# A macaron layer on eight cores: LoRA products of 32 rows, and the first FFN's norm and statistics in column halves

### Which function is being tuned?

```python
eff_W = W + lora_B @ lora_A                          # 512 x 512, rank 32
column_norm = sqrt(sum(eff_W * eff_W, axis=1))
def ffn(x): return (x @ W.T + x @ lora_A.T @ lora_B.T) / column_norm * magnitude
x = x + 0.5 * ffn(layernorm(x))                      # the change is here
x = x + attention(layernorm(x))                      # gated linear + sliding window, 32 heads, 8 KV heads
x = x + 0.5 * ffn(layernorm(x))
```

### What was edited?

The LoRA factors come as one tensor of 64 rows (rows 0 to 31 for chunks 0 and 2, rows 32 to 63 for chunks 1 and 3, B twice), so the padding with zeros goes, and each product contracts 32 rows instead of 128. The own transposes stand behind all four products, with three idle products after them. The squares of chunks 0 and 1, added on GpSimd, are summed in two column halves ahead of the fourth FFN product; those of chunks 2 and 3, added on VectorE in halves, after the past transposes. The fourth chunk, its squares, Ln, Exp, the product with the inverse norm, the addition and the statistics run in column halves.

```diff
-        lora_sb = sb("lora_sb", [P, 2, HID])
+        lora_sb = sb("lora_sb", [2 * R, 2 * P + HID])
...
-        sum_bank = state_bank
+        sum_bank = (state_bank, score_bank)
...
-            def sum_squares():
-
-                pe.wait_ge(squares_added, 1)
-                pe.matmul(sum_bank[:, :], ones[:, :], effsq[0], start=True, stop=True).then_inc(norm_summed, 1)
+            def sum_first_squares():
+
+                pe.wait_ge(two_added, 1)
+                pe.wait_ge(eff_made, 2)
+                for half in range(2):
+                    cols = slice(half * HID // 2, (half + 1) * HID // 2)
+                    pe.matmul(sum_bank[half][:, cols], ones[:, :], effsq[0][:, cols], start=True, stop=False)
+
+            def sum_last_squares(half):
+
+                cols = slice(half * HID // 2, (half + 1) * HID // 2)
+                pe.wait_ge(squares_added, half + 1)
+                pe.matmul(sum_bank[half][:, cols], ones[:, :], effsq[2][:, cols], start=False, stop=True)\
+                  .then_inc(norm_summed, 1)
...
             pe.wait_ge(lora_in, 16)
-            pe.wait_ge(lora_padded, 2)
             for k in range(KT):
-                if k == KT // 2:
-                    pe.wait_ge(x_in[OWN], 16)
-                    turn_norm(0, OWN)
-                pe.matmul(lora_bank[k][:, :], lora_sb[:, 0, k * P:(k + 1) * P], lora_sb[:, 1, :], start=True, stop=True)\
+                rows = slice(k % 2 * R, (k % 2 + 1) * R)
+                chunk = slice(k // 2 * P, (k // 2 + 1) * P)
+                pe.matmul(lora_bank[k][:, :], lora_sb[rows, chunk], lora_sb[rows, 2 * P:], start=True, stop=True)\
                   .then_inc(lora_made, 1)
+            pe.wait_ge(x_in[OWN], 16)
+            turn_norm(0, OWN)
+            keep_warm(3, norm_bank[PAST])
             ffn(0, OWN, (0, 1, 2))
+            sum_first_squares()
+            ffn(0, OWN, (3,))
             turn_norm(0, PAST)
-            sum_squares()
-            ffn(0, OWN, (3,))
+            for half in range(2):
+                sum_last_squares(half)
             ffn(0, PAST)
...
-            act.dma_start(lora_sb[0:R, :, :], lora).then_inc(lora_in, 16)
+            act.dma_start(lora_sb[:, :], lora).then_inc(lora_in, 16)
...
             for k in range(KT):
-                if k == KT // 2:
+                if k == 0:
                     copy_norm(0, OWN)
                 if k == KT - 1:
                     find_rstd(0, PAST)
+                    continue
                 act.wait_ge(eff_made, k + 1)
                 act.activation(effsq[k], effT[:, k, :], ACT.Square).then_inc(squared, 1)
+            for half in range(2):
+                cols = slice(half * HID // 2, (half + 1) * HID // 2)
+                act.wait_ge(eff_made, KT + half)
+                act.activation(effsq[KT - 1][:, cols], effT[:, KT - 1, cols], ACT.Square).then_inc(squared, 1)
             copy_norm(0, PAST)
-            act.wait_ge(norm_summed, 1)
-            act.activation(inv_norm, sum_bank[:, :], ACT.Ln, scale=4.0).then_inc(log_made, 1)
-            act.wait_ge(log_made, 1)
-            act.activation(inv_norm, inv_norm, ACT.Exp, scale=-0.5).then_inc(inverted, 1)
+            for half in range(2):
+                cols = slice(half * HID // 2, (half + 1) * HID // 2)
+                act.wait_ge(norm_summed, half + 1)
+                act.activation(inv_norm[:, cols], sum_bank[half][:, cols], ACT.Ln, scale=4.0).then_inc(log_made, 1)
+                act.wait_ge(log_made, half + 1)
+                act.activation(inv_norm[:, cols], inv_norm[:, cols], ACT.Exp, scale=-0.5).then_inc(inverted, 1)
...
                 dve.wait_ge(ffn_weighed, 1)
-                dve.wait_ge(inverted, 1)
-                dve.tensor_tensor(y, y, inv_norm, ALU.mult).then_inc(ffn_scaled, 1)
-                dve.wait_ge(ffn_scaled, 1)
-                dve.tensor_tensor(x[:, OWN, :], y, x[:, OWN, :], ALU.add).then_inc(ffn_added, 1)
+                for half in range(2):
+                    cols = slice(half * HID // 2, (half + 1) * HID // 2)
+                    dve.wait_ge(inverted, half + 1)
+                    dve.tensor_tensor(y[:, cols], y[:, cols], inv_norm[:, cols], ALU.mult).then_inc(ffn_scaled, 1)
+                    dve.wait_ge(ffn_scaled, half + 1)
+                    dve.tensor_tensor(x[:, OWN, cols], y[:, cols], x[:, OWN, cols], ALU.add).then_inc(ffn_added, 1)
+
+            def own_statistics():
+
+                for half in range(2):
+                    cols = slice(half * HID // 2, (half + 1) * HID // 2)
+                    dve.wait_ge(ffn_added, half + 1)
+                    dve.bn_stats(half_stat[:, half, :], x[:, OWN, cols]).then_inc(stats_made[1], 1)
+                dve.wait_ge(stats_made[1], 2)
+                dve.bn_aggr(meanvar[:, OWN, :], half_stat[:, :, :]).then_inc(aggregated[1], 1)
...
             def add_squares():
 
-                dve.wait_ge(three_added, 2)
-                dve.wait_ge(squared, KT)
-                dve.tensor_tensor(effsq[0], effsq[0], effsq[3], ALU.add).then_inc(squares_added, 1)
-
-            dve.memset(lora_sb[R:2 * R, :, :], 0.0).then_inc(lora_padded, 1)
+                for half in range(2):
+                    cols = slice(half * HID // 2, (half + 1) * HID // 2)
+                    dve.wait_ge(squared, KT + half)
+                    dve.tensor_tensor(effsq[2][:, cols], effsq[2][:, cols], effsq[3][:, cols], ALU.add)\
+                       .then_inc(squares_added, 1)
+
             statistics(0, OWN)
             normalise(0, OWN)
             make_eff(0)
             make_eff(1)
             make_eff(2)
             statistics(0, PAST)
-            make_eff(3)
+            make_last_eff()
             normalise(0, PAST)
             add_squares()
             weigh_ffn_own()
             add_ffn_own()
-            statistics(1, OWN)
+            own_statistics()
             normalise(1, OWN)
...
-            pool.wait_ge(eps_set, 1)
-            pool.memset(lora_sb[2 * R:P, :, :], 0.0).then_inc(lora_padded, 1)
...
-            for k in (1, 2):
-                pool.wait_ge(squared, k + 1)
-                if k == 2:
-                    pool.wait_ge(three_added, 1)
-                pool.tensor_tensor(effsq[0], effsq[0], effsq[k], ALU.add).then_inc(three_added, 1)
+            pool.wait_ge(squared, 2)
+            pool.tensor_tensor(effsq[0], effsq[0], effsq[1], ALU.add).then_inc(two_added, 1)
```

More of the change, by code:

```diff
@@ L98, in layer_program @@
         rstd = sb("rstd", [P, HALVES])
+        half_stat = sb("half_stat", [P, 2, 6])
         wq_raw = [sb(f"wq_raw{i}", [P, KT, QW]) for i in range(QBUF)]
@@ L167, in layer_program @@
             sem("tables_in"), sem("lora_in"), sem("mag_in"), sems("fw_in", KT))
-        lora_padded, squares_added, eps_set, eff_scaled, out_copied = (
-            sem(s) for s in ("lora_padded", "squares_added", "eps_set", "eff_scaled", "out_copied"))
+        squares_added, eps_set, eff_scaled, out_copied = (
+            sem(s) for s in ("squares_added", "eps_set", "eff_scaled", "out_copied"))
         eff_summed, col_summed, eff_centred = sem("eff_summed"), sem("col_summed"), sem("eff_centred")
-        three_added = sem("three_added")
+        two_added = sem("two_added")
         x_summed, out_half_made = sem("x_summed"), sem("out_half_made")
@@ L281, in ffn @@
                     if t == OWN:
-                        pe.wait_ge(eff_made, k + 1)
+                        pe.wait_ge(eff_made, k + 1 + k // (KT - 1))
                     mm = pe.matmul(ffn_bank[t][:, :], xT[:, k, t, :], effT[:, k, :], start=k == 0, stop=k == KT - 1)
@@ L318, in project_q @@
                     pe.wait_ge(xT_made[1], parts[0] // (KT // 2) + 1)
-                    pe.wait_ge(ffn_added, 1)
+                    pe.wait_ge(ffn_added, 2)
                 else:
@@ L332, in project_kv @@
                 if u == 0:
-                    pe.wait_ge(ffn_added, 2)
+                    pe.wait_ge(ffn_added, 3)
                 else:
@@ L728, in statistics @@
                 elif r == 1:
-                    dve.wait_ge(ffn_added, tile_count(r, t))
-                    dve.wait_ge(xn_made[0], tile_count(0, t))
+                    dve.wait_ge(ffn_added, 3)
+                    dve.wait_ge(xn_made[0], 2)
                 else:
@@ L735, in statistics @@
                 dve.bn_stats(stat[:, t, :], source).then_inc(stats_made[r], 1)
-                dve.wait_ge(stats_made[r], n)
+                dve.wait_ge(stats_made[r], n + (r == 1))
                 dve.bn_aggr(meanvar[:, t, :], stat[:, t, :]).then_inc(aggregated[r], 1)
@@ L771, in add_ffn_past @@
                 dve.tensor_tensor(y, y, colscale[:, :], ALU.mult).then_inc(ffn_scaled, 1)
-                dve.wait_ge(ffn_scaled, 2)
+                dve.wait_ge(ffn_scaled, 3)
                 dve.tensor_tensor(x[:, PAST, :], y, x[:, PAST, :], ALU.add).then_inc(ffn_added, 1)
@@ L778, in make_eff, with make_last_eff @@
```

(30 more changed lines are left out.)

### What does the profiler show before the change?

The page is one execution under the profiler, slowest core; times in us unless marked ns, Lnnn a source line. Parts: engine busy times, 40 slices in busy tenths (PEclk is TensorE's granted clock), DMA queues, the critical chain, the costliest instruction groups (busy, mean ns, idle before and its releaser), DMA issues.

```text
span 150.3 us, 2584 instructions; the slowest of 8 cores (149.5 to 150.3 us)
## 1 busy us (share of the span) xinstructions
PE 145.1 (97%) x716; PEld 107.8 (72%) x716; DVE 101.7 (68%) x322; ACT 98.3 (65%) x345; POOL 81.7 (54%) x83
## 2 busy tenths in 40 slices
PE   7999979999999999999999999999999999999992
PEld 7744336668578678957877887689768987776971
DVE  2375776354989598597969927991898497257832
ACT  3165232579966976997696779677967788763130
POOL 3033300363677785877777666665677568576100
PEclk9999999999999999999999999999999999999999
DMA  4999999488970595198079629304300520000002
GB/s 106 225 183 227 295 356 349 198 222 288 282 322 7 198 297 207 35 338 323 9 218 225 259 96 301 161 4 140 144 0 0 185 98 0 0 0 2 4 0 70
DMA packets 4958, 23.96 MB, mean 159 GB/s; under 512 B 560, under 2 KB 816, under 8 KB 2896
## 3 DMA queue, kind: packets, MB, share of 16 engines
q1 hardware_dynamic: 4896, 23.66, 50.5%
q10 hardware_dynamic: 48, 0.13, 0.3%
HBM read 23.53 MB, written 0.26 MB: 158 GB/s over the span
## 4 chain that ended last, share of the span: by engine, by line
PE 91%; DVE 5%; issue 1%; ACT 1%; POOL 0%; DVEq 0%; POOLq 0%
PE bank L342 18%; PE bank L327 17%; PE bank L444 5%; PE bank L483 5%; PE bank L410 5%; PE bank L479 5%; PE bank L363 4%; PE bank L365 4%; PE bank L295 4%; PE bank L469 3%; PE bank L306 3%; PE bank L524 2%; PE bank L283 2%; PE bank L392 2%; PE bank L417 2%; PE bank L459 1%
## 5 line engine op out<-in xcount | busy, mean ns | idle before, releaser
L1017 POOL TENSOR_TENSOR wo_lo<-wo_raw,wo_hi 128x512 fp32r<-128x512 f32 x32 | 40.4, 1276 | 11.8 <-ACT wo_hi L556 11.6
L327 PE MATMUL bank<-wq_raw,xT 128*128 128x512 f32 x64 | 30.2, 596 | 0.2
L342 PE MATMUL bank<-wkv_raw,xT 128*128 128x256 f32 x128 | 30.1, 379 | 0.0
L342 PEld LDWEIGHTS bank<-wkv_raw,xT 128*128 128x128 f32 x128 | 23.5, 190 | 3.2 <-issue 0.5
L556 ACT ACTIVATE wo_hi<-wo_raw 128x512 fp32r<-128x512 f32 x32 | 20.3, 639 | 0.0
L907 DVE CUSTOM_DVE_ANT_0 sc<-bank,cst 128x128 f32<-128x128 f32 x32 | 7.4, 287 | 18.0 <-PE bank L410 18.0
L995 POOL TENSOR_TENSOR rc_q<-rc_q,rs_q 128x512 f32<-128x512 f32 x8 | 12.9, 1607 | 11.6 <-DVE rs_q L825 11.6
L327 PEld LDWEIGHTS bank<-wq_raw,xT 128*128 128x128 f32 x64 | 11.0, 190 | 8.9 <-issue 8.5
L692 ACT ACTIVATE sc<-sc,scmin 128x128 f32<-128x128 f32 x32 | 12.5, 403 | 1.7 <-DVE scmin L907 1.7
L363 PE MATMUL bank<-wo_hi,o_r 128*128 128x512 f32 x28 | 13.5, 483 | 0.0
L604 ACT ACTIVATE es_q<-bank,nmax_q 128x128 f32<-128x128 f32 x32 | 11.3, 370 | 1.3 <-DVE rs_q L825 1.3
(11 more groups left out here) (125 smaller groups left out, 323.3 us busy)
## 6 DMA issues: line engine op xcount, KB each, us to landing
wq_raw<-wq_dram SPq DMA_DIRECT2D x8, 1024.0 KB, 10.3
wo_raw<-wo_dram SPq DMA_DIRECT2D x8, 1024.0 KB, 6.7
wkv_raw<-wkv_dram SPq DMA_DIRECT2D x8, 512.0 KB, 7.8
effT<-fwT_dram SPq DMA_DIRECT2D x4, 256.0 KB, 6.4
cst<-consts_dram SPq DMA_DIRECT2D x1, 512.0 KB, 15.1
x_ident<-x_own_dram SPq DMA_DIRECT2D x1, 320.0 KB, 4.4
x_ident<-x_past_dram SPq DMA_DIRECT2D x1, 256.0 KB, 7.4
mT<-mag_dram SPq DMA_DIRECT2D x1, 256.0 KB, 9.7
```

The source lines that it names most:

```text
L327: mm = pe.matmul(q_bank[:, :], xT[:, k, OWN, :], wq_raw[u % QBUF][:, k, :], start=first, stop=last)
L342: mm = pe.matmul(kv_made_in[:, t, :, :], xT[:, k, t, :], wkv_raw[u % KVBUF][:, k, :], start=k == 0, stop=k == KT - 1)
L1017: pool.tensor_tensor(wo_lo[g % OBUF][:, h, :], wo_raw[g % 2][:, h, :], wo_hi[g % OBUF][:, h, :].bitcast(F32), ALU.subtract).then_inc(wo_lo ...
```

### What were the times without the change?

| | before |
|---|---|
| time, median of 3 (lowest to highest) | 152.45 us (152.1 to 152.57) |
| time of the profiled execution | 152.39 us |
| its span on the slowest core (core 2) | 150.3 us; the cores 149.5 to 150.3 |
| granted TensorE clock, mean of each core | 0.999 to 1.000 |
| busy: PE, DVE, ACT, POOL | 145.1 (97%), 101.7, 98.3, 81.7 us |
| chain that ended last, by engine | PE 91%, DVE 5%, issue 1%, ACT 1% |
| LoRA transfer | 128 KB, 3.9 us from issue to landing |

### What was expected?

One chain was taken to bound the kernel until 20.65 us, then a nearly full TensorE carrying any shift to the end. Head 0.9 less, tail 0.35 more: about 0.55 us faster, 151.9 us, range 151.0 to 152.9.

### What happened to the run time?

Run time went up by 0.78%.

| | before | after |
|---|---|---|
| time, median of 11 runs (lowest) | 152.45 us (152.1) | 153.92 us (152.78) |
| ratio after to before | | 1.0078, 95% interval 1.0056 to 1.0101 |
| profiled execution: time, span | 152.39, 150.3 us | 153.07, 150.9 us |
| spans of the eight cores, lowest to highest | 149.5 to 150.3 | 148.6 to 150.9 |
| first projection begins, mean of the cores (latest) | 20.21 us (20.67) | 20.33 us (20.64) |

The kernel became slower by 0.8%.

The account below looks back on a forecast made before the run.

Parts of the forecast that it names:

- The head: Prologue up to the own FFN products: overlapping LoRA products let these begin near 9.65 us instead of 10.53, 0.9 less.
- five record times of eight: Four LoRA products on TensorE: the second record of each runs beside the first of the next, 2.5 us in all.
- The tail: Third FFN product to the end of the own statistics: 5.85 us with a wait, against 5.47 before, 0.35 more.
- what follows the first half's Exp: End of the own statistics: Ln and Exp in halves 1.5 us; last product and addition halves, half statistics, aggregate 1.6.
- A shift of the start is a shift of the end: From 20.65 us TensorE is nearly full, so the net 0.55 us gained before it was taken to reach the end.
- The slow side: 32-row LoRA products overlap nothing or keep the array at the slow rate: head 0.6 later, 153.4 us; slower had 0.18.

### Why was the prediction wrong?

The forecast was 151.9 us, 0.55 faster, from a head (up to the first own FFN product) 0.9 shorter and a second part of the prologue 0.35 longer, with that shift carried to the end. Measured was 0.78% slower, about 1.2 us.

The main cause is a load that comes too late further on. The third block of query weights (Wq) is issued when the first key projection is done and needed 9 us later; in the profiled execution it took up to 10.3 us, and TensorE waited 1.5 and 0.9 us on two cores. With that load alone moved ahead of its neighbour in the queue, the runs of the changed kernel without a late core fell from 153.34 us (median of five) to 152.22 (median of four); the kernel before took 152.45 and 152.5 beside them. Single late cores (the last point below) bring the rest.

- *The head, 0.9 earlier*: right in direction, measured 0.62. The first own FFN product begins at 9.29 us in the mean of the cores, 9.91 before. The LoRA products overlapped better than estimated (five record times of eight, 2.5 us): both of a pair start together, and the eight records take 1.99 us, where four records of the 128-row products took 1.72 at the full rate, 3.44 for eight. This agrees with the Trainium skill, "TensorE: Matmul & The Clock Gate", Part 3, by which small products in different row groups run at once. But the LoRA transfer, 192 KB now and 128 before, lands after 4.80 us in the mean and not 3.70, and takes part of it back. The two misses go against each other, so that the size came out near is partly luck.
- *The tail (from there to the first projection), 0.35 longer*: mis-sized. From the first own FFN product to the first projection it is 11.03 us in the mean, 10.30 before: 0.73 longer. The term that failed is what follows the first half's Exp: the sum had the second half's Ln and Exp (0.75) and then 1.6 us, 2.35 in all. The chain doesn't wait for the second Exp: VectorE does six half operations and the aggregate in a row from the end of the first, 15.40 to 18.10 on the slowest core, 2.70 us. A half product or addition on its own takes 0.42 to 0.45 us, not half of 0.70. So the prologue gave nothing: the first projection begins 0.12 later in the mean.
- *A shift of the start is a shift of the end*: this failed most. The first unit behind the prologue has its own chain and its own load. Its first masking operation on VectorE came 0.42 us sooner against TensorE, which shortened the stretch from one group of query projections to the next but one, in which the load is needed, on cores without a wait (10.26 us, 10.68 before), and took away the cover under which a late load had cost nothing. The prediction put the wait for this load at nothing; on the slowest core it was 1.5 us.
- *The slow side*: it named the LoRA products staying at the slow rate, with 153.4 us, on all cores. That happens, but on single cores. A core with a mean clock of 0.978 to 0.989, or one of 153 us and more at full clock, stood in 5 of 10 runs of the changed kernel, in 4 of 8 with the load moved, in 2 of 10 with the LoRA part alone, in none of 9 with the column halves alone, and in 1 of 32 of the kernel before. The one that was profiled stood idle for 0.58 us between warm-up and LoRA products, as their transfer landed late, and its LoRA products took 3.78 us. With the load moved and two more warm-up products none was left (0 of 12 runs). The cores with 0.978 to 0.989 were not profiled, so their mechanism is shown only by their going.

With the load moved and the longer warm-up the changed kernel takes 152.6 us, ratio 1.0009 (0.9996 to 1.0021): neither gain nor loss, and 0.4 us above the 152.22 of the runs without a late core that had the shorter warm-up. The LoRA part alone (152.81 us) waits for its sum of squares, the column halves alone (153.12) start the first projection 0.8 later.

What stays open is why the third Wq load lands later: 8.47 us in the mean of the eight cores, 7.81 before. The lost cover is 0.42 us of what core 6 waits; the rest is a landing later than any in the trace before (8.9 us at most). With the LoRA part alone the mean was 7.4 and with the halves alone 8.3, so one execution of each doesn't tell a shift from scatter. As the halves alone, with the smaller LoRA transfer, had waits of 0.4 and 0.2 us too, the larger transfer is not needed for it.

### What carries over to other kernels?

When a prologue changes, look for the first load in the stretch behind it and compare its landing with its need on every core: a wait that is hidden today is the next limit, and with eight cores the unluckiest sets the time. Splitting a chain into halves moves the limit to the engine that does all the halves in order; add up that engine's operations, at their measured half price. A transfer that feeds the first real products after warm-up needs slack on its slowest core, or the warm-up must cover it.

### What did the runs show of the hardware?

- Products of 32 rows on rows 0 to 31 and 32 to 63, in different banks, overlap in pairs: four of 512 columns took 1.99 us, where the 128-row ones took 0.86 us each.
- On one core with an idle gap of 0.58 us ahead of the first LoRA product, after warm-up products that had all run at the slow rate (22 records in 5.06 us), TensorE stayed at that rate for some 7 us more (first clock row at 13.70 us). Three cores with a gap of 0.48 to 0.77 us whose warm-up had already sped up (the same products in 4.30 to 4.60 us) ran the LoRA products in 1.99 us. Three cores whose warm-up had run at the slow rate throughout, but with gaps of 0.16 to 0.40 us, took 1.99 to 2.28 us.
- In the kernel before, with the load moved or not, the first masking operation of VectorE began 1.63 us behind the start of the scores' products, in the other kernels 1.21, on all cores at full clock; in the second unit it is 1.20 everywhere. With the LoRA part alone 0.35 us stood behind the first masking operation instead (0.56 us from its start to the next one's, 0.21 elsewhere), and the first to the third projection group took 10.60 us. No run isolates what in the instruction stream makes it.
